# Layer normalisation: GpSimd applies two of a chunk's four tiles beside ScalarE, and VectorE takes the sign of the mean

### Which function is being tuned?

```
def _layernorm(x, axis=-1, eps=1e-05):
    m = jnp.mean(x, axis=axis, keepdims=True)
    v = jnp.var(x, axis=axis, keepdims=True)
    return (x - m) / jnp.sqrt(v + eps)

x = _layernorm(x + attn0(x))    # rotary attention, 8 heads
x = _layernorm(x + ffn0(x))     # 8 experts that choose their tokens
x = _layernorm(x + attn1(x))    # attention to sinks and a window
x = _layernorm(x + ffn1(x))     # linear layer in blockwise 6 bit
x = _layernorm(x + attn2(x))    # tree attention
x = _layernorm(x + ffn2(x))     # linear layer by signs
x = _layernorm(x + attn3(x))    # graph attention, with a normalisation inside
x = _layernorm(x + ffn3(x))     # 16 experts, two for each token
```

### Which lines change?

VectorE writes a second small tile per chunk, the mean times -1. GpSimd then makes the shift with one multiply, and applies scale and shift to tiles 2 and 3 of the chunk itself, before the next chunk's power. ScalarE applies tiles 0 and 1. A chunk of x is ready when both engines have counted it. Beside this the loads of the dense experts' second weights count on the semaphore of the other constants of that stage, in place of one of their own; four waits in that stage change with it.

```diff
--- before.py
+++ after.py
@@ -85,6 +85,7 @@
     k.vareps = sb("ln_var_eps", [128, NT], FP32)
     k.rstd = sb("ln_rstd", [128, NT], FP32)
     k.shift = sb("ln_shift", [128, NT], FP32)
+    k.minus = sb("ln_minus_mean", [128, NT], FP32)
     k.norms = k.norms_tr = 0
     k.links = Links(sem("dve_chain"))
     shared = {}
@@ -98,7 +99,7 @@
     k.share = share
 
 
-    k.ln_sems = [sem("ln_" + w) for w in ("var_done", "pool_chain", "rstd_done", "x_done", "transposed", "xT_done")]
+    k.ln_sems = [sem("ln_" + w) for w in ("var_done", "pool_chain", "rstd_done", "x_done", "x_done_pool", "transposed", "xT_done")]
     k.loaded, k.tables = sem("consts_loaded"), sem("tables_loaded")
 
 
@@ -135,15 +136,17 @@
 
     s = Stage()
     stats, mv, vareps, rstd, shift = k.stats, k.mv, k.vareps, k.rstd, k.shift
+    minus = k.minus
     n = k.norms
     nt = k.norms_tr
     k.norms += NCH
-    vard, pool_chain, rstdd, normd, trd, xTd = k.ln_sems
+    vard, pool_chain, rstdd, normd, normd_pool, trd, xTd = k.ln_sems
     if xT is not None:
         k.norms_tr += NCH
 
     def x_ready(eng, c):
         eng.wait_ge(normd, n + c + 1)
+        eng.wait_ge(normd_pool, n + c + 1)
 
     def xT_ready(eng, c):
         eng.wait_ge(xTd, nt + c + 1)
@@ -161,19 +164,24 @@
             k.links(dve, last)
             nc.vector.tensor_scalar(vareps[:, 4 * c:4 * c + 4], mv[:, 4 * c:4 * c + 4, 1], LN_EPS, None,
                                     ALU.add).then_inc(vard, 1)
+            nc.vector.tensor_scalar(minus[:, 4 * c:4 * c + 4], mv[:, 4 * c:4 * c + 4, 0], -1.0, None,
+                                    ALU.mult).then_inc(vard, 1)
 
         for c in range(NCH):
             stat(c)
 
     def gpsimd(pool):
         for c in range(NCH):
-            pool.wait_ge(vard, n + c + 1)
+            pool.wait_ge(vard, 2 * (n + c) + 1)
             ts = slice(4 * c, 4 * c + 4)
             nc.gpsimd.tensor_tensor(rstd[:, ts], vareps[:, ts], k.half[:, 0:4], ALU.pow).then_inc(pool_chain, 1)
-            pool.wait_ge(pool_chain, 2 * (n + c) + 1)
-            nc.gpsimd.tensor_tensor(shift[:, ts], mv[:, ts, 0], rstd[:, ts], ALU.mult).then_inc(pool_chain, 1)
-            pool.wait_ge(pool_chain, 2 * (n + c) + 2)
-            nc.gpsimd.tensor_scalar(shift[:, ts], shift[:, ts], -1.0, None, ALU.mult).then_inc(rstdd, 1)
+            pool.wait_ge(pool_chain, n + c + 1)
+            pool.wait_ge(vard, 2 * (n + c) + 2)
+            nc.gpsimd.tensor_tensor(shift[:, ts], minus[:, ts], rstd[:, ts], ALU.mult).then_inc(rstdd, 1)
+            pool.wait_ge(rstdd, n + c + 1)
+            for t in range(4 * c + 2, 4 * c + 4):
+                last = nc.gpsimd.tensor_scalar(x[:, t, :], src[:, t, :], rstd[:, t:t + 1], shift[:, t:t + 1], ALU.mult, ALU.add)
+            last.then_inc(normd_pool, 1)
 
     def tensor(pe):
         for c in range(NCH):
@@ -187,7 +195,7 @@
     def scalar(act):
         def apply(c):
             act.wait_ge(rstdd, n + c + 1)
-            for t in range(4 * c, 4 * c + 4):
+            for t in range(4 * c, 4 * c + 2):
                 last = nc.scalar.activation(x[:, t, :], src[:, t, :], ACT.Identity, scale=rstd[:, t:t + 1], bias=shift[:, t:t + 1])
             last.then_inc(normd, 1)
@@ -831,7 +839,7 @@
-    dense_loaded, y_kept = sem(name + "_dense_loaded"), sem(name + "_y_kept")
+    y_kept = sem(name + "_y_kept")
...
-                         w2_d[F * e:F * e + F, :].rearrange("(f p) d -> p f d", p=128)).then_inc(dense_loaded, 16)
+                         w2_d[F * e:F * e + F, :].rearrange("(f p) d -> p f d", p=128)).then_inc(consts, 16)
...
-        pool.wait_ge(consts, 64)
+        pool.wait_ge(consts, 64 + 16 * DENSE)
...
-        pe.wait_ge(consts, 64)
+        pe.wait_ge(consts, 64 + 16 * DENSE)
...
-        pe.wait_ge(dense_loaded, 16 * DENSE)
...
-        dve.wait_ge(consts, 64)
+        dve.wait_ge(consts, 64 + 16 * DENSE)
```

### What does the profiler show before the change?

The page is one execution under the profiler, slowest core; times in us unless marked ns, Lnnn a source line. Parts: engine busy times, 40 slices in busy tenths (PEclk is TensorE's granted clock), DMA queues, the critical chain, the costliest instruction groups (busy, mean ns, idle before and its releaser), DMA issues.

```text
span 1121.8 us, 22114 instructions
## 1 busy us (share of the span) xinstructions
PE 868.2 (77%) x7480; PEld 633.2 (56%) x7480; DVE 752.6 (67%) x1797; ACT 615.4 (55%) x1143; POOL 439.9 (39%) x486
## 2 busy tenths in 40 slices
PE   4899999999999968649805336799563259999994
PEld 3677888778887756435503326333352247766663
DVE  4677776777777646775507694544447766988886
ACT  3556666566665653207504304888441357888885
POOL 2545545455454330077862402000241561435352
PEclk9899999999999977968955555799866759999998
DMA  6000000100000011015340000000000000010001
GB/s 216 10 20 21 0 19 0 32 0 0 0 0 1 1 38 40 1 43 130 35 83 19 1 0 1 1 2 2 1 0 1 1 20 11 20 28 19 28 9 37
DMA packets 40089, 25.02 MB, mean 22 GB/s; under 512 B 6216, under 2 KB 37920, under 8 KB 40032
## 3 DMA queue, kind: packets, MB, share of 16 engines
q1 hardware_dynamic: 30880, 18.40, 5.7%
q0 software_dynamic: 4928, 3.79, 2.6%
q10 hardware_dynamic: 4224, 2.10, 0.7%
HBM read 18.18 MB, written 6.09 MB: 22 GB/s over the span
## 4 chain that ended last, share of the span: by engine, by line
PE 46%; DVE 20%; POOL 15%; ACT 9%; issue 8%; DMA 1%; ACTq 0%; SPq 0%; POOLq 0%; DVEq 0%
PE psum L454 9%; PE psum L426 5%; PE psum L1380 4%; PE psum L440 4%; ACT x L191 4%; PE psum L1392 4%; POOL m_sums L900 4%; POOL m_w L1348 3%; PE psum L1920 3%; POOL area L893 2%; PE psum L406 2%; ACT area L2035 2%; DVE a_nmax L609 2%; POOL area L654 2%; PE psum L401 2%
## 5 line engine op out<-in xcount | busy, mean ns | idle before, releaser
L538 ACT ACTIVATE area<-psum,a_nmax 128x128 f32<-128x128 f32 (+2 forms) x192 | 104.8, 581 | 110.8 <-DVE a_nmax L609 97.0
L454 PE MATMUL psum<-area 128*128 128x129 f32 x1152 | 157.4, 282 | 3.2 <-DVE acc L620 1.8
L654 POOL TENSOR_TENSOR area<-area 128x512 f32<-128x512 f32 x64 | 81.1, 1267 | 180.8 <-DVE area L602 180.7
L454 PEld LDWEIGHTS psum<-area 128*128 128x128 f32 x1152 | 138.6, 192 | 13.4 <-issue 3.9
L609 DVE TENSOR_REDUCE a_nmax<-psum 128x1 f32<-128x128 f32 (+7 forms) x128 | 97.0, 758 | 70.6 <-PE psum L429 68.6
L172 POOL TENSOR_TENSOR ln_rstd<-ln_var_eps,half_exponent 128x4 f32<-128x4 f32 x36 | 38.5, 1069 | 238.5 <-DVE ln_var_eps L162 238.0
L426 PE MATMUL psum<-area 128*128 128x512 f16 (+3 forms) x576 | 116.0, 329 | 4.7 <-ACT area L510 3.6
L1476 DVE TENSOR_TENSOR area<-area 128x512 f16<-128x512 f32 x128 | 88.4, 732 | 26.8 <-ACT area L1447 23.5
L548 ACT ACTIVATE area<-psum 128x128 f32<-128x128 f32 (+2 forms) x192 | 87.0, 488 | 25.9 <-PE psum L440 25.9
L1441 ACT ACTIVATE area<-psum,m_b1T 128x512 f32<-128x512 f32 x128 | 85.2, 687 | 28.3 <-DVE area L1476 18.4
L1392 PEld LDWEIGHTS psum<-area 128*128 128x128 f16 x1536 | 91.0, 98 | 16.0 <-issue 1.3
(11 more groups left out here) (318 smaller groups left out, 1774.9 us busy)
## 6 DMA issues: line engine op xcount, KB each, us to landing
m_w<-L_ffn_W_in SPq DMA_DIRECT2D x32, 128.0 KB, 2.1
area<-L_ffn_W_in SPq DMA_DIRECT2D x15, 256.0 KB, 3.1
x<-L_attn_x_in SPq DMA_DIRECT2D x4, 256.0 KB, 5.0
m_rows<-x SPq DMA_DIRECT2D x4, 256.0 KB, 2.4
m_sums<-x SPq DMA_DIRECT2D x4, 256.0 KB, 3.4
m_sums<-area SPq DMA_DIRECT2D x4, 256.0 KB, 3.6
acc<-m_sums ACTq DMA_DIRECT2D x4, 256.0 KB, 4.4
area<-m_sums ACTq DMA_DIRECT2D x4, 256.0 KB, 5.0
```

The costliest lines, as they stand in the source:

```text
L454: last = nc.tensor.matmul(o, PT[:, no % RING, j, :], vo[:, b, 4 * g + j, 0:129], start=(g == 0 and j == 0), stop=(4 * g + j == ORDER[p]))
L538: last = nc.scalar.activation(P[:, p % 2, 512 * hf:512 * hf + m], S[sl + hf][:, 0:m], ACT.Exp, bias=nmax[:, p % 2:p % 2 + 1])
L654: nc.gpsimd.tensor_tensor(qk32[:, r % 2, :], t1[:, (r + 1) % 2, :], t2[:, (r + 1) % 2, :], ALU.add).then_inc(qk_sum, 1)
```

### How fast was the old version?

| What | Value |
|---|---|
| Time, median of 3 runs (range) | 1123.63 us (1122.52 to 1123.68) |
| Time of the profiled execution, and its span | 1124.46 us, 1121.8 us |
| Busy: TensorE matmul, VectorE, ScalarE, GpSimd | 77%, 67%, 55%, 39% of the span |
| Chain that ended last, by engine | TensorE 46%, VectorE 20%, GpSimd 15%, ScalarE 9% |
| Applying the normalisation on ScalarE (L191) | 128 instructions to x and 16 more to another tile; 4% of the chain, into x |
| Power -0.5 on GpSimd (L172) | 36 instructions, 1069 ns each |
| First and second multiply of the shift on GpSimd (L174, L176) | 36 each, 207 and 256 ns |

### Faster or slower?

Slower: a run takes 0.51% more time than it did.

| What | Before | After |
|---|---|---|
| Median time | 1123.92 us (6 runs, 1122.52 to 1125.25) | 1129.62 us (6 runs, 1127.53 to 1132.34) |
| Ratio to before | 1 | 1.0051, 95% interval 1.0036 to 1.0066 |
| Span of the profiled execution | 1121.8 us | 1127.9 us |
| GpSimd, ScalarE busy | 439.9 us, 615.4 us | 465.5 us, 589.2 us |

The page after: the chain that ended last, by engine. Before, GpSimd held 15% of it and ScalarE 9%.

A forecast was written before the change was run, and what follows sets the result against it. ScalarE was taken to bound a normalisation before the change, GpSimd after it. Six normalisations gaining 0.75 us give 4.5 us, less 0.4 us for VectorE, 4.1 us: 1119.5 us, 8 times in 10 between 1116 and 1138 us.

The forecast's parts named there:

- GpSimd becomes the engine that sets the pace: In a normalisation, GpSimd replaces ScalarE as the bounding engine: power, multiply and two applies run serially, the next chunk's power behind.
- An apply costs GpSimd 0.32 us, a chunk 2.05 us: GpSimd's chunk: 1.05 power, 0.21 multiply, 0.15 gaps, 0.64 for two cheap multiply-adds; four chunks take 8.2 us.
- the break-even of 0.42 us: Time per apply on GpSimd at which a normalisation would neither gain nor lose.
- the other case that the forecast had worked out: Applies on GpSimd at 0.66 us, chunk 2.75, eight normalisations about 2 us longer, kernel near 1139 us; slower had chance 0.38.
- The last norm gains and loses nothing: The last normalisation was left out of the gain, as it has no copies to displace.
- Six norms gain 0.75 us each, and two gain nothing: Six of nine normalisations end about 0.75 us sooner, 4.5 us in all; the pre-quantized-layer and last ones excepted.
- The norm ahead of the quantized layer gains and loses nothing: The normalisation ahead of the quantized layer hangs on VectorE, so it was left out of the gain.
- The sign on VectorE costs 0.4 us: VectorE's extra small instructions cost about 0.4 us in total, where its statistics are the chain.
- The moved weight semaphore costs nothing: Counting the dense experts' second weight loads on the shared semaphore should cost nothing.

### Why the prediction missed

The forecast was 1119.5 us, a gain of 4 us; measured was 1129.62, a loss of 5.7 us. The main cause is GpSimd's own time for two applies a chunk, 0.45 us each, in a row with the power and the shift of the next chunk; in the last norm GpSimd's finish is also what ends the launch. With ScalarE applying all tiles and the rest of the change kept, the kernel took 1118.71 us: the applies cost 10.9 us, and the sign moved to VectorE, with the merged semaphore, brought 5.2 us.

- *GpSimd becomes the engine that sets the pace.* Right. After the change the chain inside a norm is power, shift, two applies, and the next chunk's power behind them; with one apply instead of two a chunk took 1.80 us instead of 2.23, and the kernel 1119.73 us.
- *An apply costs GpSimd 0.32 us, a chunk 2.05 us.* This step failed. The apply took 0.448 us (median), a chunk 2.23 us, and it lay past the break-even of 0.42 us that the forecast itself had named. So the six norms that were to bring 0.75 us each brought nothing: 12.35 us against 12.31. The cost had been taken from two multiplies by constants, and no row had the multiply-add with a scale and shift per partition; the other case that the forecast had worked out, 0.66 us an apply as for a compare, did not come about either.
- *The last norm gains and loses nothing.* This step failed too, and it is the largest single place of the loss against the kernel before: 2.6 us. The forecast looked at ScalarE, which has no copies there that the change could displace. But in the traces of all eight kernels the launch ended 4.9 us after GpSimd's last instruction: the DRAIN that closes GpSimd's program ended 4.7 us after it, that of ScalarE 0.04 us after ScalarE's last apply (POOLq and ACTq are the sequencers of the two). Before, GpSimd's last work was its last shift, done at 1116.86 us, while ScalarE still applied until 1118.54:

```profile
1116.63 0.23 POOL L176 TENSOR_SCALAR ln_shift<-ln_shift 128x4 f32<-128x4 f32 x1
...
L2404 POOLq DRAIN  x1: 4937/4937/4937, 1116.6 to 1116.6; - x1
L2404 ACTq DRAIN  x1: 1672/1672/1672, 1116.9 to 1116.9; - x1
```

  With the change, it is its last apply, at 1122.96 of a span of 1127.9:

```profile
1122.08 0.88 POOL L183 TENSOR_SCALAR x<-acc,ln_rstd,ln_shift 128x128 f32<-128x128 f32 x2
...
L2411 POOLq DRAIN  x1: 5601/5601/5601, 1122.0 to 1122.0; - x1
```

  A clearing of 1.70 us added behind GpSimd's last shift, for which nothing waits, moved the end of the trace by 1.6 us. Against the kernel in which ScalarE applies everything, the eight applies on GpSimd in the last norm, 3.6 us of work, made the time from that norm's start to the end 3.3 us longer.
- *Six norms gain 0.75 us each, and two gain nothing.* That makes eight; the ninth, the norm inside graph attention, was not priced. It lost: 12.06 us against 11.28. Like the last norm it has no copies, so that ScalarE alone had needed 1.6 us a chunk and GpSimd's 2.23 us are longer: from the first power to the end of the last apply the last norm went from 8.11 to 9.00 us, and this one from 9.72 to 10.50. Both times it is about 1.5 us above the last norm (1.61 and 1.50), for a reason that the last norm does not have. There VectorE multiplies by the weight and adds the bias chunk by chunk while GpSimd still works on later chunks, and GpSimd's instructions stretch. The timeline of the changed kernel (start, length, engine, line):

```profile
887.47 1.01 POOL L177 TENSOR_TENSOR ln_rstd<-ln_var_eps,half_exponent 128x4 f32<-128x4 f32 x1
...
889.67 0.68 DVE L2398 TENSOR_TENSOR area<-area,n_gamma 128x512 f32<-128x512 f32 x1
889.70 1.51 POOL L177 TENSOR_TENSOR ln_rstd<-ln_var_eps,half_exponent 128x4 f32<-128x4 f32 x1
890.38 0.69 DVE L2400 TENSOR_TENSOR acc<-area 128x512 f32<-128x512 f32 x1
890.99 0.69 DVE L2398 TENSOR_TENSOR area<-area,n_gamma 128x512 f32<-128x512 f32 x1
891.29 0.44 POOL L180 TENSOR_TENSOR ln_shift<-ln_minus_mean,ln_rstd 128x4 f32<-128x4 f32 x1
891.71 0.69 DVE L2400 TENSOR_TENSOR acc<-area 128x512 f32<-128x512 f32 x1
...
891.84 1.32 POOL L183 TENSOR_SCALAR area<-acc,ln_rstd,ln_shift 128x128 f32<-128x128 f32 x2
```

  The power takes 1.51 us instead of 1.01, the shift 0.44 instead of 0.20, the two applies 1.32 instead of 0.88, all beside VectorE's two-input instructions. By the Trainium skill, page "SBUF — State Buffer", section "Who interferes with whom", a VectorE instruction with two SBUF inputs contends with a GpSimd instruction that reads SBUF; this trace agrees, with 1.51 us against 1.01. The stretching is not what the change added, though: the 0.8 us are the longer chunk, as in the last norm. The kernel before is stretched too, in a power and in a second multiply that elsewhere take 1.04 and 0.23 us:

```profile
888.39 1.44 POOL L172 TENSOR_TENSOR ln_rstd<-ln_var_eps,half_exponent 128x4 f32<-128x4 f32 x1
...
890.20 0.72 POOL L176 TENSOR_SCALAR ln_shift<-ln_shift 128x4 f32<-128x4 f32 x1
```

- *The norm ahead of the quantized layer gains and loses nothing.* Right: its applies ended 2.7 us later, and the next norm began the same 47.8 us after its start.
- *The sign on VectorE costs 0.4 us.* It costs nothing that the traces show, and takes 0.33 us off the time from the power to the first apply. In the kernel in which ScalarE applies everything, GpSimd is done with three of its four chunks before VectorE's multiplies begin inside graph attention, and that norm takes 9.60 us instead of 11.28: from the first power to the last apply it is only 0.4 us longer than the last norm (8.04 against 7.61), where the kernel before had 1.6. The launch also ends 0.8 us sooner, with GpSimd's last shift. The forecast had booked this removal only inside GpSimd's chunk, and so had not seen that the change was two changes with opposite signs.
- *The moved weight semaphore costs nothing.* It was not run alone. In the traces no stage between the norms shows a difference that it would explain.

Between the traces of the two kernels the span grew by 6.1 us: 2.6 us in the last norm and the end, 0.85 in the norm inside graph attention and what follows it, 0.44 where GpSimd prepares the sign weights later, and 2.4 in a search of the experts at a lower granted clock of TensorE, which no run ties to the change; the rest cancels to some 0.2 us.

The 10.9 us that the applies cost are not all placed. With the applies on GpSimd only in the three norms without transposes the loss is 5.8 us against the kernel in which ScalarE applies everything, and the trace shows 2.5 us of it inside graph attention and 3.3 us at the end. With the applies only in the six transposing norms it is 4.4 us, of which the trace shows 0.5 us in each of five norms and 0.1 us in the sixth, and 0.4 us where GpSimd prepares the sign weights later. About 2 us of the 10.9 stay unplaced, which is about as much as the interval of that difference.

### What carries over to other kernels?

Before work goes to an idle engine, write its whole chain per chunk, in program order, with measured times of exactly that form; an engine that holds the serial step of the next chunk is not idle while it helps. Run the parts of a change separately in thought: here moving a sign, together with the merged semaphore, won 5.2 us, and sharing the applies lost 10.9. Look for what ends the launch after the last data, too: an engine off the chain of data may be the one whose finish counts.

### What did the runs show that was not expected?

The launch ended 4.9 us after GpSimd's last instruction in eight traces of eight kernels, wherever that instruction lay: GpSimd's closing DRAIN took 4.7 us beyond the work before it. What it does in that time no trace shows. The chain of waits shows none of this, as it ends with ScalarE's last applies in the kernels in which ScalarE applies all of the last norm.

The search in the first experts, the same instructions in each kernel, took from 38.5 to 42.8 us between its first and last of 15 rounds, with the granted clock of TensorE in that stretch. The clock changes there between full and half speed, so that the figures are means. Windows of 425 to 470 us (time, busy time and instructions of TensorE, weight load, VectorE, ScalarE, GpSimd, then granted clock, DMA share and GB/s): the kernel before and the changed kernel,

```profile
425.00:470.00 45.00, 35.96 (x178) 23.56 (x179) 30.79 (x80) 12.98 (x20) 0.00 (x0) 0.84 0.11 25
425.00:470.00 45.00, 38.12 (x172) 25.63 (x170) 29.26 (x76) 12.74 (x20) 0.00 (x0) 0.74 0.11 25
```

and the one that applies on GpSimd only in the three norms without transposes:

```profile
425.00:470.00 45.00, 34.44 (x185) 21.40 (x186) 31.96 (x83) 13.68 (x21) 0.00 (x0) 0.92 0.11 25
```

At 0.74 of full speed the search took 42.75 us, at 0.92 it took 38.54, at 0.84 (the kernel before) 40.4. With the first norm as in the changed kernel it was 42.75 in one trace and 40.5 in two others, so single traces can differ here by 2.3 us with the same norm ahead, and no run ties that to the change in the norm ahead of it. What tips the clock there was not tried.
